# Column sums of the scaled second weight: one TensorE multiplication of a GpSimd sum in place of eight

### What does this kernel compute?

```python
def hypergraph_conv(x, adj, W, b):
    H = (adj != 0).astype(x.dtype)
    w = adj.reshape(N, -1)[:, :C]
    xw = jnp.einsum('ncd,hd->nch', x, W)
    Dn = jnp.einsum('nce,ne->nc', H, w);  Dn = jnp.where(Dn > 0, 1.0 / Dn, 0.0)
    Be = H.sum(axis=1);                   Be = jnp.where(Be > 0, 1.0 / Be, 0.0)
    m = Be[:, :, None] * jnp.einsum('nce,nch->neh', H, xw)
    return Dn[:, :, None] * jnp.einsum('nce,neh->nch', H, m) + b
...
    h = jax.nn.relu(hypergraph_conv(x, adj, W1, b1))      # 512 -> 1024
    h = layer_norm(h, gamma, beta)
    y = hypergraph_conv(h, adj, W2, b2)                   # 1024 -> 512
...
x = _layernorm(x + (y + x), axis=-1)
```

### What does the change do?

The eight multiplications of the low parts are taken out of the first projection. GpSimd adds the eight low parts (into `centred[:, 1]`, the last result into `yl[:, 1]`), and TensorE multiplies that sum by ones once, behind step 2 of the second projection. Other work of the first batch gets other places: the statistics, the transposes, the product with beta and three of the aggregations later or at other steps, ScalarE's copy of the transposed operator ahead of the copy of the beta product, and VectorE's split of the first operator ahead of the last four beta adds.

```diff
--- before.py
+++ after.py
@@ -153,6 +153,7 @@
         w2_stage = [half[:, i] for half in w2_halves for i in range(HT // 2)]
         beta_sum = wbb[:]
         sum_high, sum_low = spare[:, 0], spare[:, 1]
+        low_partial, low_sum = centred[:, 1], yl[:, 1]
 
 
         consts_loaded, b2_loaded = sem("consts_loaded"), sem("b2_loaded")
@@ -171,6 +172,7 @@
         w1h_first_ready, w1l_first_ready = sem("w1h_first_ready"), sem("w1l_first_ready")
         w2h_ready, w2l_ready = sem("w2h_ready"), sem("w2l_ready")
         colsum_done, cbb_ready = sem("colsum_done"), sem("cbb_ready")
+        low_steps, low_sum_ready = sem("low_steps"), sem("low_sum_ready")
         ones_r_ready, sum_high_ready, sum_low_ready = (
             sem(n) for n in ("ones_r_ready", "sum_high_ready", "sum_low_ready"))
         beta_steps, w2beta_done, wbb_ready = (sem(n) for n in ("beta_steps", "w2beta_done", "wbb_ready"))
@@ -205,9 +207,9 @@
 
         block = ctx.enter_context(nc.Block())
 
-        T_AT, FOLD_AT, BETA_AT, Y_AT, EARLY_BETA = (2, 6), (1, 3), (2, 3), ((3, 0), (3, 6)), 3
-
-        LATE_ADD, LAST_HALF_AT = 5, 4
+        T_AT, FOLD_AT, BETA_AT, Y_AT, EARLY_BETA = (2, 5), (1, 5), (2, 6), ((3, 2), (3, 7)), 3
+
+        LATE_ADD, LAST_HALF_AT, LOW_SUM_AT = 5, 4, (1, 2)
 
         BE_STEPS, DREC_STEPS, D_STEPS, VAR1_STEPS, SUM_STEPS = 2, 9, 10, 6, HT - 1
 
@@ -446,9 +448,10 @@
                 if ht == 0:
                     pe.wait_ge(ones_r_ready, 1)
                 pe.matmul(p_agg[:], ones_r[:], w2h[:, ht], start=ht == 0, stop=False)
-                last = pe.matmul(p_agg[:], ones_r[:], w2l[:, ht], start=False, stop=ht == HT - 1)
-                if ht == HT - 1:
-                    last.then_inc(colsum_done, 1)
+
+            def add_low_column_sums():
+                pe.wait_ge(low_sum_ready, 1)
+                pe.matmul(p_agg[:], ones_r[:], low_sum, start=False, stop=True).then_inc(colsum_done, 1)
 
             def weight_beta():
 
@@ -506,6 +509,8 @@
                 if (i, ht) == (T_AT if first else (0, 1)) and not last_batch:
                     transpose_operator(b + 1)
 
+                if (i, ht) == LOW_SUM_AT and first:
+                    add_low_column_sums()
                 if (i, ht) == (FOLD_AT if first else (1, 2)):
                     statistics(b, last_batch)
                     if not first and not last_batch:
@@ -555,7 +560,9 @@
             def body(b, first, last_batch):
                 for ht in range(W1_TILES if first else 0, HT):
                     hidden(b, ht)
-                    if ht == 1:
+                    if ht == 0 and b == 1:
+                        aggregate_y(0, pieces(0)[2])
+                    if ht == (2 if b == 1 else 1) and not first:
                         aggregate_y(b - 1, pieces(b - 1)[-1])
                     if ht == (6 if first else 5) and not last_batch:
                         operator(b + 1)
@@ -573,7 +580,7 @@
                     if i == (3 if first else 2) and not last_batch:
                         aggregate_x(b + 1, 2)
                         aggregate_x(b + 1, 3)
-                    if i == 3 and not last_batch:
+                    if i == 3 and not first and not last_batch:
                         aggregate_y(b, of_batch[2])
                 if last_batch:
                     aggregate_y(b, of_batch[-1])
@@ -728,9 +735,9 @@
                     act.wait_ge(beta_steps, HT)
                     act.activation(sum_high, beta_sum, ACT.Copy).then_inc(sum_high_ready, 1)
                     scale_last_graphs(b + 1)
+                    copy_gt(b + 1)
                     act.wait_ge(w2beta_done, 1)
                     act.activation(wbb[:], p_at[0][:], ACT.Copy).then_inc(wbb_ready, 1)
-                    copy_gt(b + 1)
                 of_batch = pieces(b)
 
                 def normalised_half(piece):
@@ -1126,7 +1133,6 @@
             residual_after = (3, 4)
 
             def finish_first(of_batch):
-                split_gt(0)
                 centre(0, of_batch[0])
                 centre(0, of_batch[1])
                 residual(0, 0)
@@ -1197,6 +1203,7 @@
                 add_square(b, HT - 1)
                 sum_blocks(b, 1)
                 if first:
+                    split_gt(0)
                     for ht in range(HT // 2, HT):
                         add_beta(ht)
                     scale_operator(1)
@@ -1294,8 +1301,22 @@
 
             pool.wait_ge(consts_ready, 1)
 
+            def add_low_tiles():
+                pool.wait_ge(w2l_ready, 2)
+                pool.tensor_tensor(low_partial, w2l[:, 0].bitcast(F32), w2l[:, 1].bitcast(F32), ALU.add)\
+                    .then_inc(low_steps, 1)
+                for ht in range(2, HT):
+                    pool.wait_ge(w2l_ready, ht + 1)
+                    pool.wait_ge(low_steps, ht - 1)
+                    if ht < HT - 1:
+                        pool.tensor_tensor(low_partial, low_partial, w2l[:, ht].bitcast(F32), ALU.add).then_inc(low_steps, 1)
+                    else:
+                        pool.tensor_tensor(low_sum, low_partial, w2l[:, ht].bitcast(F32), ALU.add).then_inc(low_sum_ready, 1)
+
             def body(b, first, last_batch):
-                if not first:
+                if first:
+                    add_low_tiles()
+                else:
                     root2(b - 1, GB - 1)
                 pool.wait_ge(var1_steps, VAR1_STEPS * (b + 1))
                 pool.tensor_tensor(rstd1, var1, neghalf[:], ALU.pow).then_inc(rstd1_ready, 1)
```

### What does the profiler show before the change?

The page is one execution under the profiler, slowest core; times in us unless marked ns, Lnnn a source line. Parts: engine busy times, 40 slices in busy tenths (PEclk is TensorE's granted clock), DMA queues, the critical chain, the costliest instruction groups (busy, mean ns, idle before and its releaser), DMA issues.

```text
span 228.0 us, 3956 instructions; the slowest of 8 cores (226.6 to 228.0 us)
## 1 busy us (share of the span) xinstructions
PE 216.9 (95%) x1067; PEld 182.9 (80%) x1067; DVE 176.9 (78%) x407; ACT 114.2 (50%) x193; POOL 23.8 (10%) x41
## 2 busy tenths in 40 slices
PE   7897999999999999999999999999999999999960
PEld 6885788888888888888888888888888888888950
DVE  4796997898798799968667599948666688857972
ACT  3575979314523997612135796703134796402241
POOL 1000000002012220001012230001012130010220
PEclk9999999999999999999999999999999999999996
DMA  4999516000000008501300013000000003000044
GB/s 103 299 254 245 166 46 174 13 1 0 0 3 1 0 24 185 208 1 50 137 0 0 3 45 142 0 3 0 0 1 3 1 37 147 1 3 1 0 92 92
DMA packets 6501, 14.15 MB, mean 62 GB/s; under 512 B 592, under 2 KB 1104, under 8 KB 6096
## 3 DMA queue, kind: packets, MB, share of 16 engines
q1 hardware_dynamic: 6192, 13.65, 20.6%
q10 hardware_dynamic: 288, 0.26, 0.6%
HBM read 9.71 MB, written 4.19 MB: 61 GB/s over the span
## 4 chain that ended last, share of the span: by engine, by line
PE 83%; DMA 6%; issue 3%; DVE 2%; SPq 2%; ACT 1%; POOL 0%; POOLq 0%; DVEq 0%; ACTq 0%
PE p_main L393 12%; PE p_main L394 12%; PE p_main L398 12%; PE p_main L541 9%; PE p_main L543 9%; PE p_main L542 9%; DMA x_sb<-w2t 6%; PE p_at L385 5%; PE p_stat L541 2%; PE p_stat L542 2%; PE p_stat L543 2%; PE p_agg L494 1%; PE p_agg L491 1%; PE p_agg L492 1%; DVE t_sb L1073 1%
## 5 line engine op out<-in xcount | busy, mean ns | idle before, releaser
L393 PE MATMUL p_main<-ath,w1h 128*128 128x512 f32 x120 | 47.1, 393 | 1.4 <-ACT rr L671 1.4
L398 PE MATMUL p_main<-atl,w1h 128*128 128x512 f32 x120 | 46.8, 390 | 0.0
L394 PE MATMUL p_main<-ath,w1l 128*128 128x512 f32 x120 | 46.7, 389 | 0.0
L541 PE MATMUL p_main<-w2h,rh 128*128 128x512 f32 x96 | 38.0, 396 | 0.0
L543 PE MATMUL p_main<-w2h,rl 128*128 128x512 f32 x96 | 37.5, 390 | 0.0
L542 PE MATMUL p_main<-w2l,rh 128*128 128x512 f32 x96 | 37.4, 390 | 0.0
L757 ACT ACTIVATE yh<-centred,small 128x512 fp32r<-128x512 f32 x15 | 10.8, 723 | 49.6 <-DVE centred L1030 40.0
L1167 DVE TENSOR_TENSOR rl<-rr,rh 128x512 fp32r<-128x512 f32 x32 | 22.0, 689 | 9.8 <-ACT rr L671 9.8
L393 PEld LDWEIGHTS p_main<-ath,w1h 128*128 128x128 f32 x120 | 22.5, 188 | 6.7 <-issue 2.1
L666 ACT ACTIVATE rh<-p_main,vectors_sb 128x512 fp32r<-128x512 f32 x32 | 21.7, 678 | 9.3 <-PE p_main L398 9.3
L398 PEld LDWEIGHTS p_main<-atl,w1h 128*128 128x128 f32 x120 | 22.5, 188 | 4.7
(11 more groups left out here) (184 smaller groups left out, 361.9 us busy)
## 6 DMA issues: line engine op xcount, KB each, us to landing
x_sb<-x SPq DMA_DIRECT2D x3, 1024.0 KB, 6.6
out<-t_sb SPq DMA_DIRECT2D x3, 1024.0 KB, 4.8
x_sb<-x SPq DMA_DIRECT2D x4, 256.0 KB, 6.2
resid<-w1t SPq DMA_DIRECT2D x2, 512.0 KB, 11.3
x_sb<-w2t SPq DMA_DIRECT2D x1, 1024.0 KB, 13.2
t_sb<-w2t SPq DMA_DIRECT2D x1, 1024.0 KB, 11.8
adjt_sb<-adjt SPq DMA_DIRECT2D x3, 256.0 KB, 3.1
out<-t_sb SPq DMA_DIRECT2D x3, 256.0 KB, 3.4
```

The costliest lines, as they stand in the source:

```text
L393: pe.matmul(p_main[ht % MAIN][:], w1h[:, dt, cols], ath[:, dt], start=dt == 0, stop=False)
L394: pe.matmul(p_main[ht % MAIN][:], w1l[:, dt, cols], ath[:, dt], start=False, stop=False)
L398: last = pe.matmul(p_main[ht % MAIN][:], w1h[:, dt, cols], atl[:, dt], start=False, stop=dt == DT - 1)
L541: pe.matmul(acc, rh[:, ht, rows], w2h[:, ht, piece.cols], start=ht == 0, stop=False)
```

### What were the times without the change?

| what | value |
|---|---|
| time, median of 3 (lowest to highest) | 229.36 us (229.13 to 230.77) |
| the profiled execution's own time | 229.55 us |
| its span, slowest core | 228.0 us (cores 226.6 to 228.0) |
| TensorE multiplications (PE), busy | 216.9 us, 95% |
| VectorE (DVE) busy | 176.9 us, 78% |
| ScalarE (ACT) busy | 114.2 us, 50% |
| GpSimd (POOL) busy | 23.8 us, 10% |
| chain that ended last, by engine | PE 83%, DMA 6%, issue 3%, DVE 2% |

### What was expected?

TensorE was taken to bound the first batch without gaps; 1.59 us of multiplications saved, less a stall of 0.1 to 0.6 us and a further 0.25 us, gave a net 1.0 us: 228.4 us, range 227.6 to 229.3.

### Did it help?

New time over old: 1.0132, so slower.

The changed kernel takes 233.19 us (median; before 229.34 us in the same runs), a ratio of 1.0132 with a 95% interval of 1.0096 to 1.0168: slower by about 3.0 us (2.2 to 3.9 us by the interval). The two medians lie 3.85 us apart; the ratio is taken from the executions in which no die ran at a lowered clock, which leaves out one of the six, of 259.05 us. The profiled execution took 233.11 us, its span on the slowest core is 231.6 us (cores 228.7 to 231.6).

The account below looks back on a forecast made before the run.

Parts of the forecast that it names:

- Seven multiplications less: TensorE, first batch: of eight low column-sum multiplications one is left, so seven go, 7 x 0.227 = 1.59 us.
- GpSimd's add takes about 1.2 us, under 2.0: On GpSimd: about 1.2 us per add; even at 2.0 us the last sum is ready by 45, before TensorE's 46.3.
- A stall of 0.1 to 0.6 us: TensorE reaches the statistics at 48.6 and waits for VectorE's second block sum, ending 47.88 + 0.71: 0.1 to 0.6 us.
- The move of ScalarE's work: ScalarE's scaled operator comes 0.6 us later, at 54.6; copy of the beta product then delays the next aggregation by 0.25 us.
- the net saving: Next aggregation at about 57.1 us instead of 58.16, a net 1.0 us, which gapless TensorE keeps to the end.
- The way to slower: GpSimd adds take 3.5 us each or hold VectorE up; low sum near 50, TensorE waits 4 us: 232 us; chance 0.03.

### Why was the prediction wrong?

The prediction was 228.4 us (227.6 to 229.3), with 0.94 on no change beyond 1% and 0.03 on slower by more; measured were 233.19 us, a ratio of 1.0132.

The main cause: GpSimd's seven adds hold VectorE up, and TensorE, which sets the end, waits for VectorE. Beside each add one VectorE instruction is stretched: the last four instructions that make low parts of the second weight take 1.78 us instead of 0.74, a sum of squares 1.78 instead of 0.68, one difference 1.34 instead of 0.69 and a copy of four elements 0.78 instead of 0.17. VectorE's busy time rises from 176.9 to 183.0 us at an unchanged 407 instructions. The last low part and the second block sum, which the statistics need, come late (the block sum at 51.1 us instead of 47.5, mean of the cores); TensorE waits 1.12 us for the one and 1.25 us for the other, and everything behind is late. With the adds left out and all else of the change kept, the kernel took 0.9961 of the time before; with the adds put beside the otherwise unchanged kernel, 1.0194. Against the changed kernel's 1.0132 the adds cost 0.0171, about 3.9 us, and turn a gain of 0.9 us into a loss of 3.0. The Trainium skill, page "SBUF — State Buffer", section "SBUF: two separate sides", states that GpSimd and VectorE share a pair of ports under an exclusive lock. VectorE contends for it, by that section, with an instruction that has two inputs in SBUF, the on-chip memory (against a GpSimd instruction that reads SBUF), or that runs in a two-port mode, and the one that comes second "fully blocks". The trace agrees, in both directions: VectorE's two-input instructions were stretched as above, and an add of 1.29 us became 4.60 us behind a stream of them. No run here looks at the ports themselves; what the runs show is that the adds stretch VectorE's instructions, and by how much.

Point by point:

- Seven multiplications less are worth 1.59 us: right within the noise. With the other work at its new places and no adds, taking them out was worth 0.0074 of the time, 1.7 us (give or take 0.7).
- GpSimd's add takes about 1.2 us, under 2.0, and its sum is there in time: right as a duration, 1.29 us when not held up, and TensorE did not wait for the sum. The 1.2 us was an estimate from the 4497 ns for 2048 elements that the Trainium skill's "GPSIMD Engine Reference", section "3.1 Elementwise — side-by-side cycle accounting", states; the trace agrees with it, at 1.29 us.
- "A stall of 0.1 to 0.6 us, more if GpSimd's adds slow VectorE", at the statistics: this is the step that failed. The slowing of VectorE was named and put at nothing in the sum, which went on as if VectorE's times stood; the runs put it at 3.6 us of delay of the second block sum. With the adds left out TensorE was held there for about 0.14 us on the slowest core, so the 0.1 to 0.6 without them was right. In the changed kernel the wait was 1.25 us, behind another of 1.12 us for the last low part, which was expected to be out at 42.9 and came at about 45.4. The length of an add was checked only against who needs its result, not against which VectorE instructions run beside it.
- The move of ScalarE's work leaves a wait of 0.25 us before the next aggregation, and the net saving is 1.0 us: right for the change without its adds, but for the size of the wait, which was about 0.47 us in each kernel with the other work at its new places. Without the adds the change gained 0.0039, 0.9 us (0.4 to 1.4), and that aggregation started at 57.2 us instead of 57.8 (mean of the cores).
- The way to slower was named with the right actor, GpSimd holding VectorE up, but told as seven slow adds and a low sum near 50 us. The sum was not the late thing (it was there at 47.2 us, and TensorE took it at 48.65), VectorE's own work was. The 232 us given for that way is near the 233.19 measured by luck, as it comes from a wait of 4 us for the low sum that did not occur. And 0.03 for it was far too little: seven adds of over a microsecond beside an engine that the trace of before shows busy for 4.91 of the 5 us from 32 to 37 are no remote case.

### What carries over to other kernels?

Work moved to an idle GpSimd is not free because GpSimd is idle: count its adds and copies as time taken from VectorE as well (here each of seven adds of 128x512 stretched one VectorE instruction, by 0.6 to 1.1 us), and ask how much slack VectorE has up to the next thing that another engine waits for. With copies in place of the adds, 1.4 us of stretching moved the block sum by no more than 0.5 us, as VectorE's waits took the rest. Test such a move in two cheap halves: the new work beside the old kernel with its result unread, and the new schedule without the new work. The first shows the contention by itself, the second what the schedule would give if there were none; here +1.9% and -0.4%. The halves need not add up: part of the first was a fall of TensorE's clock (1.3 us on the mean of the cores) that the changed kernel did not have.

### What did the runs show of the hardware?

- A GpSimd add that became ready while VectorE ran two-input instructions back to back got no turn for a while: it was issued at 23.09 us, VectorE had its first gap at 26.54, and the add ended at 27.69, 4.60 us for work of 1.29. It did get in between two back-to-back VectorE instructions at 36.8, 39.1, 41.4, 43.7 and 46.0 us. What decides when it does was not tried.
- Not only the large instructions were held: a VectorE copy of four elements per partition took 0.78 us instead of 0.17 beside an add, while VectorE's compare-and-count instructions of 128x128 beside the same add kept their 0.28 us.
- A one-input GpSimd copy of 128x512, 0.62 us by itself, collides with VectorE too, but less: four of seven copies stretched a two-input VectorE instruction, by 0.16 to 0.42 us, and three stretched none, one of them while VectorE was idle.
- With the adds beside the otherwise unchanged kernel, TensorE had one wait of 2.6 us. Behind it the granted clock fell to 0.50 (1.2 GHz) for about six microseconds on the slowest core, and from 52 to 58 us its mean was 0.72 to 0.74 on five others, while cores 3 and 7, with waits of 2.59 and 2.61 us, stayed at 1.00. From the block sum to the next batch's first aggregation cores 3 and 7 took 10.26 and 10.28 us, as in the kernel before (10.25 to 10.30), the five 11.8 to 11.9, the slowest 13.2: the lower clock cost 1.5 to 2.9 us. In the changed kernel, with waits of 1.12 and 1.25 us, the mean from 30 to 62 us was 1.00 on all eight cores. There the delay of VectorE came out in two waits instead of one, and no clock was lost; that the split is the reason was not tried.
